# Three fields' embedding rows moved from GpSimd's gathers to single-row transfers by SyncE and ScalarE

## The edit

Three fields are left out of GpSimd's gathers instead of one: field 23 of tile 2, and fields 23 and 22 of tile 3. Each has 128 rows; SyncE issues the first 288 of these 384 transfers and ScalarE the last 96, in 24 bursts of four, each behind an `x_high` of tiles 1 to 3. The row numbers are made earlier, as byte offsets into a table for each field. SyncE issues only the first four weight loads; the others, the numeric inputs and the constants are issued by ScalarE in its own program order. VectorE's interaction sums are cut in three pieces with other work between them. In the last tile, the last chunk's turn comes after the chunk before it is done, and the two matmuls that begin layer 2's sums are put ahead of the last chunk's matmuls. Some buffers share memory so that all fits.

```diff
-LATE = 1
+
 LATE_CHUNK = CHUNKS - 2
-LATE0 = 2 * LATE_CHUNK + 2 - LATE
+LATE = [(2, 2 * LATE_CHUNK + 1), (3, 2 * LATE_CHUNK + 1), (3, 2 * LATE_CHUNK)]
+LATE_TILES = [2, 3]
+
+SP_ROWS = 2 * P + STACK
+ACT_BURST = 4
+
+ACT_CHUNK0 = CHUNKS + 5
+LATE_FIELDS = [2 * LATE_CHUNK, 2 * LATE_CHUNK + 1]
...
         def is_late(t, c):
-            return t == LAST and c == LATE_CHUNK
+            return t in LATE_TILES and c == LATE_CHUNK
 
         def slot_of(t, c):
-            return CHUNKS if is_late(t, c) else c
+            return CHUNKS + LATE_TILES.index(t) if is_late(t, c) else c
...
+        def late_numbers(eng, n0, count):
+
+            numbers = [eng.alloc_register(f"late{n}") for n in range(n0, n0 + count)]
+            eng.load(numbers, late_cols[0:1, n0:n0 + count])
+            return numbers
+
+        def late_row(eng, n, number):
+
+            i, p = n // P, n % P
+            tile, field = LATE[i]
+            a = field % 2
+            where = bass.ds(eng.snap(number, donate=True), ROW_BYTES)
+            to = g[p:p + 1, CHUNKS + LATE_TILES.index(tile), a * ROW:(a + 1) * ROW]
+            eng.dma_start(to.bitcast(U8), late_bytes[field][:, where]).then_inc(late_in[i], 16)
+            eng.free_register(number)
+
+        late_bytes = {f: late_tables[f].rearrange("v k -> (v k)").bitcast(U8).rearrange("(a b) -> a b", a=1)
+                      for f in LATE_FIELDS}
+
         @block.sync
         def _(sp):
             by_tile = x_cat.rearrange("(t p) f -> p t f", p=P)
 
-            def weight(i):
-                if i >= RING:
-
-                    sp.wait_ge(lo_made, 2 * (i - RING + 1))
-                sp.dma_start(raw[:, i % RING, :], weights[i]).then_inc(raw_in[i % RING], 16)
-
-            def numeric_stacks(k0, k1):
-
-                for k in range(k0, k1):
-                    n = NSEL0 if k == 1 else NCOLS
-                    sp.dma_start(hidden[k * STACK:k * STACK + NROWS, 0:n], numeric[:, 0:n])\
-                      .then_inc(num_in, 16)
-
             sp.dma_start(cat[:, 0, :], x_cat[0:P, :]).then_inc(cat_in[0], 16)
-            weight(0)
-            weight(1)
-            weight(2)
+            sp.dma_start(late_cols[:, :], late_cat).then_inc(late_cat_in, 16)
+            sp.dma_start(raw[:, 0, :], weights[0]).then_inc(raw_in[0], 16)
+            sp.dma_start(raw[:, 1, :], weights[1]).then_inc(raw_in[1], 16)
+            sp.dma_start(raw[:, 2, :], weights[2]).then_inc(raw_in[2], 16)
             sp.dma_start(cat[:, 1:TILES, :], by_tile[:, 1:TILES, :]).then_inc(cat_in[1], 16)
-            sp.dma_start(late_row[:, :], late_cat).then_inc(late_cat_in, 16)
-            weight(3)
-            weight(4)
-            weight(5)
-            sp.wait_ge(num_zeroed, 1)
-            numeric_stacks(0, 2)
-            weight(6)
-            numeric_stacks(2, 3)
-            weight(7)
-            sp.dma_start(consts[:, :], row_consts).then_inc(consts_in, 16)
-            numbers = [sp.alloc_register(f"late_number{i}") for i in range(STACK)]
-
-            def late_rows(first, end):
-                for n in range(first, min(end, LATE * P)):
-                    if n % STACK == 0:
-                        sp.load(numbers, late_row[0:1, n:n + STACK])
-                    a, p = 2 - LATE + n // P, n % P
-                    sp.dma_start(g[p:p + 1, CHUNKS, a * ROW:(a + 1) * ROW],
-                                 table[bass.ds(sp.snap(numbers[n % STACK]), 1), :]).then_inc(late_in, 16)
-
-            for i in range(8, ITEMS):
-                weight(i)
-            sp.wait_ge(late_ready, LATE)
-            late_rows(0, LATE * P)
+            sp.dma_start(raw[:, 3, :], weights[3]).then_inc(raw_in[3], 16)
+            sp.wait_ge(late_ready, 1)
+            for n0 in range(0, SP_ROWS, STACK):
+                for k, number in enumerate(late_numbers(sp, n0, STACK)):
+                    late_row(sp, n0 + k, number)
...
-                    for a in range(2 - LATE if late else 2):
+                    for a in range(2):
+                        if late and (t, 2 * c + a) in LATE:
+                            continue
...
+            def weight(i):
+
+                act.wait_ge(lo_made, 2 * (i - RING + 1))
+                act.dma_start(raw[:, i % RING, :], weights[i]).then_inc(raw_in[i % RING], 16)
+
+            def numeric_stacks(k0, k1):
+
+                for k in range(k0, k1):
+                    n = NSEL0 if k == 1 else NCOLS
+                    act.dma_start(hidden[k * STACK:k * STACK + NROWS, 0:n], numeric[:, 0:n])\
+                      .then_inc(num_in, 16)
...
+                weight(c + RING)
                 if c + 2 <= W1_ITEMS + 1:
                     high_part(c + 2)
+                if c == 1:
+                    act.wait_ge(num_zeroed, 1)
+                    numeric_stacks(0, 1)
+                if c == 2:
+                    numeric_stacks(1, 3)
+                if c == 4:
+                    act.dma_start(consts[:, :], row_consts).then_inc(consts_in, 16)
...
+            late = iter(range(SP_ROWS, len(LATE) * P, ACT_BURST))
+
+            def rows_by_act():
+                n0 = next(late)
+                for k, number in enumerate(late_numbers(act, n0, ACT_BURST)):
+                    late_row(act, n0 + k, number)
+
+            def chunk(t, c):
+                x_high(t, c)
+                if t * CHUNKS + c >= ACT_CHUNK0 and (t == 1 or c >= 4) and (t < LAST or c < LATE_CHUNK):
+                    rows_by_act()
+                if c % 2 or c == CHUNKS - 1:
+                    squares(t, c // 2)
...
-                    cols = slice(a * P, (a + 1) * P)
-                    dve.tensor_scalar(late_row[:, cols], late_wrap[:, cols], float(VOCAB - 1),
-                                      float((LATE0 + a) * VOCAB), ALU.min, ALU.add).then_inc(late_ready, 1)
+
+                dve.tensor_scalar(late_cols[:, :], late_wrap, float(VOCAB - 1), float(ROW_BYTES),
+                                  ALU.min, ALU.mult).then_inc(late_ready, 1)
...
-            def interactions(t):
+            def field_sums(t):
                 dve.wait_ge(summed, 2 * (t + 1) * GROUPS)
                 dve.tensor_reduce(s_vec[:, :], field_sum[:, t % 2, :, :].rearrange("p j k -> p k j"), AX.X,
                                   ALU.add).then_inc(fm_step, 1)
+
+            def all_sums(t):
                 dve.wait_ge(fm_step, 5 * t + 1)
                 dve.tensor_tensor(s_all[:, :], s_vec[:, :], num_terms[:, t, 0:ROW], ALU.add)\
                    .then_inc(fm_step, 1)
                 dve.wait_ge(squared, (t + 1) * GROUPS)
                 dve.tensor_reduce(fm_b[:, :], sq_sum[:, t % 2, :], AX.X, ALU.add).then_inc(fm_step, 1)
+
+            def interactions(t):
                 dve.wait_ge(fm_step, 5 * t + 3)
-                dve.tensor_tensor_reduce(junk_fm[:, :], s_all[:, 0:K], s_all[:, 0:K], 0.5, 0.0,
+                dve.tensor_tensor_reduce(junk_fm, s_all[:, 0:K], s_all[:, 0:K], 0.5, 0.0,
...
+            late_row_numbers()
...
-                interactions(t - 1)
+                field_sums(t - 1)
+                x_low(t, 2)
                 sums(t, 0)
-                x_low(t, 2)
                 x_low(t, 3)
-                sums(t, 1)
+                all_sums(t - 1)
                 hidden2_low(t - 1)
                 x_low(t, 4)
+                interactions(t - 1)
+                sums(t, 1)
...
+            field_sums(LAST)
+            all_sums(LAST)
...
-                    step(t, c)
+                    if t < LAST or c < CHUNKS - 2:
+                        step(t, c)
+                if t == LAST:
+
+                    layer1_a(t, CHUNKS - 2)
+                    layer1_b(t, CHUNKS - 2)
+                    turn_rows(t, CHUNKS - 1)
+                    pe.wait_ge(relu2, LAST)
+                    for acc, at in parts:
+                        pe.matmul(acc, pick, num_r[:, at:at + QUARTER], start=True, stop=False)
                 layer1_last(t)
```

More of the change, by code:

```diff
@@ L10 @@
 I32 = mybir.dt.int32
+U8 = mybir.dt.uint8
 ALU = mybir.AluOpType
@@ L17 @@
 ROW = K + 1
+ROW_BYTES = 4 * ROW
 BATCH = 512
@@ L43, with deepfm_kernel @@
 SLOTS = 3
-LATE = 1
 LATE_CHUNK = CHUNKS - 2
-LATE0 = 2 * LATE_CHUNK + 2 - LATE
+LATE = [(2, 2 * LATE_CHUNK + 1), (3, 2 * LATE_CHUNK + 1), (3, 2 * LATE_CHUNK)]
[4 more added lines that the diff above has]
+LATE_FIELDS = [2 * LATE_CHUNK, 2 * LATE_CHUNK + 1]
 def chunks_of(j):
     return 2 * j, min(2 * j + 2, CHUNKS)
-def deepfm_kernel(nc, x_cat, late_cat, table, numeric, row_consts, weights, out):
+def deepfm_kernel(nc, x_cat, late_cat, table, late_tables, numeric, row_consts, weights, out):
     with ExitStack() as ctx:
@@ L66, in deepfm_kernel @@
         cat = sb("cat", [P, TILES, FIELDS], I32)
-        wrap = sb("wrap", [P, TILES * FIELDS])
         field_base = sb("field_base", [P, TILES, FIELDS], I32)
         rows = sb("rows", [P, TILES, FIELDS], I32)
-        g = sb("g", [P, CHUNKS + 1, 2 * ROW])
-        late_row = sb("late_row", [1, LATE * P], I32)
```

(99 more changed lines are left out.)

## The computation

```python
lin = bias + x_num @ w_num + lin_cat[fid, x_cat].sum(axis=1)
vn = x_num[:, :, None] * v_num[None, :, :]
vc = v_cat[fid, x_cat]
v = jnp.concatenate([vn, vc], axis=1)
sum_v = v.sum(axis=1)
interactions = 0.5 * (sum_v * sum_v - (v * v).sum(axis=1)).sum(axis=1, keepdims=True)
deep_in = jnp.concatenate([x_num, vc.reshape(vc.shape[0], -1)], axis=1)
h = jax.nn.relu(deep_in @ W1 + b1)      # 1677 -> 1024
h = jax.nn.relu(h @ W2 + b2)            # 1024 -> 512
h = jax.nn.relu(h @ W3 + b3)            # 512 -> 256
deep_out = h @ Wo + bo
return lin + interactions + deep_out
```

## Where the time went without the edit

| | |
|---|---|
| median of 3 runs | 212.13 us (210.86 to 215.09) |
| profiled execution, its own time | 212.25 us |
| its span in the profile | 210.5 us, 2446 instructions |
| granted TensorE clock, mean | 0.886 of full speed |
| TensorE (PE) busy | 148.3 us (70%), 647 matmuls |
| VectorE (DVE) busy | 78.1 us (37%) |
| ScalarE (ACT) busy | 60.3 us (29%) |
| GpSimd (POOL) busy | 98.5 us (47%) |

### Profiler output for the unedited kernel

The page is one execution under the profiler, slowest core; times in us unless marked ns, Lnnn a source line. Parts: engine busy times, 40 slices in busy tenths (PEclk is TensorE's granted clock), DMA queues, the critical chain, the costliest instruction groups (busy, mean ns, idle before and its releaser), DMA issues.

```text
span 210.5 us, 2446 instructions
## 1 busy us (share of the span) xinstructions
PE 148.3 (70%) x647; PEld 111.0 (53%) x647; DVE 78.1 (37%) x221; ACT 60.3 (29%) x162; POOL 98.5 (47%) x110
## 2 busy tenths in 40 slices
PE   0396132049988399993299777965932999999995
PEld 0274021026666276771286555844621787877893
DVE  3252210053991557900154215302210235343543
ACT  3452030026953375300213212401110331332420
POOL 4777777533577172577173770671774440000000
PEclk9999658557999669999579999998896799999999
DMA  5988462235688272123122330121342030000000
GB/s 175 334 176 162 39 145 25 29 102 123 207 222 237 48 185 20 15 27 27 13 18 14 26 27 11 19 23 10 26 28 23 10 29 2 0 0 0 3 0 0
DMA packets 6951, 13.57 MB, mean 64 GB/s; under 512 B 2805, under 2 KB 2938, under 8 KB 6938
## 3 DMA queue, kind: packets, MB, share of 16 engines
q0 software_dynamic: 3296, 3.43, 18.3%
q1 hardware_dynamic: 3642, 9.98, 15.1%
HBM read 13.41 MB, written 0.00 MB: 64 GB/s over the span
## 4 chain that ended last, share of the span: by engine, by line
PE 43%; another core or an unknown queue 35%; DVE 6%; ACT 6%; issue 4%; DMA 3%; POOL 1%; ACTq 0%
PE acc L720 7%; PE acc L730 7%; PE acc L727 6%; DVE w_lo L468 4%; PE xt_ps L698 3%; DMA g<-in_table,rows 2%; ACT w_hi L299 2%; ACT x_hi L311 1%; PE ht_ps L690 1%; PE ht_ps L683 1%; PE acc L793 1%; PE acc L790 1%; PE acc L789 1%; PE acc L745 1%
## 5 line engine op out<-in xcount | busy, mean ns | idle before, releaser
L290 POOL DMA_INDIRECT g<-in_table,rows x103 | 97.7, 948 | 72.1 <-DVE field_sum L505 33.0
L720 PE MATMUL acc<-w_hi,x_hi 128*128 128x512 f32 x90 | 33.1, 452 | 22.0 <-ACT x_hi L311 15.8
L311 ACT ACTIVATE x_hi<-xt_ps 128x128 fp32r<-128x128 f32 x52 | 14.4, 276 | 100.6 <-remote 56.8
L496 DVE TENSOR_TENSOR x_lo<-xt_ps,x_hi 128x128 fp32r<-128x128 f32 x52 | 15.0, 288 | 70.3 <-ACT x_hi L311 54.7
L727 PE MATMUL acc<-w_lo,x_hi 128*128 128x512 f32 x90 | 35.2, 475 | 0.0
L720 PEld LDWEIGHTS acc<-w_hi,x_hi 128*128 128x128 f32 x90 | 18.0, 214 | 28.7 <-ACT x_hi L311 18.3
L730 PE MATMUL acc<-w_hi,x_lo 128*128 128x512 f32 x90 | 31.5, 434 | 0.6 <-issue 0.6
L468 DVE TENSOR_TENSOR w_lo<-raw,ht_ps 128x512 fp32r<-128x512 f32 x25 | 16.6, 683 | 22.5 <-remote 13.8
L730 PEld LDWEIGHTS acc<-w_hi,x_lo 128*128 128x128 f32 x90 | 18.5, 209 | 6.6 <-issue 1.9
L299 ACT ACTIVATE w_hi<-raw 128x1024 fp32r<-128x1024 f32 x18 | 19.0, 1054 | 5.5 <-DMA raw<-in_weights 5.3
L690 PE MATMUL ht_ps<-w_hi,ident_r 128*128 128x512 f32 x19 | 9.2, 529 | 13.4 <-DVE w_lo L468 7.0
(11 more groups left out here) (130 smaller groups left out, 175.5 us busy)
## 6 DMA issues: line engine op xcount, KB each, us to landing
raw<-in_weights SPq DMA_DIRECT2D x18, 512.0 KB
g<-in_table SPq DMA_DIRECT2D x128, 0.3 KB
g<-in_table,rows POOLq DMA_INDIRECT x103
hidden<-in_numeric SPq DMA_DIRECT2D x2, 108.1 KB
consts<-in_row_consts SPq DMA_DIRECT2D x1, 129.0 KB
hidden<-in_numeric SPq DMA_DIRECT2D x1, 100.1 KB
cat<-in_x_cat SPq DMA_DIRECT2D x1, 39.0 KB
cat<-in_x_cat SPq DMA_DIRECT2D x1, 13.0 KB, 1.6
```

Of the source, the lines that this page charges most:

```text
L290: pool.indirect_dma_start(g[:, slot_of(t, c), a * ROW:(a + 1) * ROW], None, table, bass.IndirectOffsetOnAxis(rows[:, t, 2 * c + a:2 * c + ...
L311: act.activation(x_hi[:, n % SLOTS, :], xt(n), ACT.Copy).then_inc(xhi_done, 1)
L496: dve.tensor_tensor(x_lo[:, n % SLOTS, :], xt(n), x_hi[:, n % SLOTS, :].bitcast(F32), ALU.subtract).then_inc(xlo_done, 1)
L720: pe.matmul(acc[:, :], x_hi[:, n % SLOTS, :], w_hi[:, c, w], start=(c == 0), stop=False)
```

## Timing with the edit

The changed kernel took 227.5 us (median of 10 runs, 223.5 to 231.3) against 212.3 us before (median of 10): a ratio of 1.061 with a 95% interval of 1.053 to 1.068. It is slower by 6%, and above the range of the prediction.

What follows compares the result with a forecast made beforehand. GpSimd's 103 gathers were taken to set the pace, then TensorE to the end. Gathers (2.5 us) and split sums (1 to 2), with loads nothing and the tail some 0.3 either way, made about 4: 212.1 - 4 = 208 us, range 198 to 225.

Steps and rivals of the forecast that it cites:

- Two gathers fewer: GpSimd's chain: two gathers removed save 2.5 us, counted nearly whole because they stand ahead of the smooth last stretch.
- The split sums: VectorE: a 1.85 us block leaves the front of the field sums GpSimd waits for, twice; counted 1 to 2 us.
- The loads on ScalarE: The weights' issues move to ScalarE under the same condition on the low parts; counted as nothing.
- SyncE must do 0.63 us a row: SyncE's 288 rows, from near 10 us, the last wanted near 190 us, need 0.63 us each; taken as just enough.
- ScalarE's bursts: ScalarE's 24 bursts of four cost 1.6 us each at the free rate, but mostly fall where it stands still anyway.
- The strongest way to be slower: 288 rows at 0.8 us take 232 us, tile 1 and 2 bursts 3 to 4 us: about 228 us; over 2% slower 0.32.

Runs made afterwards that it cites:

- the exact twin: The changed kernel with only the last tile's field 23 by rows (128 by SyncE from 6 us, none by ScalarE): 212.2 us, 0.995 of the kernel before.

## Looking back

### Why the prediction was wrong

The forecast was 208 us, 4 us less than before. Measured were 227.5 us against 212.3 (medians), a ratio of 1.061 (1.053 to 1.068).

The main cause: the single-row transfers that took over from two gathers. The step that failed is their price: the sum counted the rows at nothing as long as they came in time, and it was some 14 us: with 256 more rows and two gathers fewer the ratio is 1.061 instead of 0.995, the rest of the program being the same. Two runs show it, one for each engine. With 128 spare rows issued by SyncE, for nothing and with no wait added ahead of the last store, a kernel took 222.0 us where one with 128 rows alone took 214.4: 7.6 us, or 0.06 us a row, nearly all of it lost before the gathers ended. (The two differ also in the tile whose field came by rows, and each ran four times; the exact twin took 212.2 us at another time.) And with ScalarE's 96 rows and SyncE's last 32 taken out of the changed kernel, for one more gather, it took 1.034 of the kernel before (1.013 to 1.054) instead of 1.061, and the last tile 28.0 us instead of 33.3. With one field by SyncE, no rows by ScalarE and everything else of the change kept, it took 0.994 to 0.995 of the kernel before: the rest of the change can't be told from nothing.

Step by step:

1. *Two gathers fewer are 2.5 us of GpSimd's chain, and count nearly whole.* This gain didn't come. There are two fewer, 101 instead of 103, but the last one starts at 176.0 us instead of 170.5, since GpSimd's idle time grew from 72.1 to 79.3 us. Gathers wait until the buffers of the tile before have been turned, squared and summed, so whatever holds up ScalarE and VectorE holds up GpSimd too. What two gathers fewer are worth with no rows in their place, no run shows.

2. *The split sums take 1 to 2 us away.* Not shown: with the sums split, the tail reordered and the loads on ScalarE, but 128 rows for the last tile as in the kernel before, the ratio was 0.994 with an interval of 0.977 to 1.011, or 0.995 (0.988 to 1.002) when the rows began early. A gain of 1 to 2 us is 0.5 to 0.9% and lies inside both. GpSimd's wait behind the field sums, which it should have shortened, was 33.0 us before, and 29.1 and 33.3 us in these two.

3. *The loads on ScalarE count as nothing.* This held, by the same runs, as far as their intervals go.

4. *SyncE must do 0.63 us a row and just manages.* It did 0.67 us (192.97 us for 288 rows) and issued the last at 199.2 us, 7 us before TensorE turned that chunk (206.26 us). So the question that the prediction put about these rows, whether they come in time, was answered rightly, and it was the wrong question. It took SyncE to be an engine beside the path whose only risk is to be late. The spare rows show what it left out: rows that nobody waits for made the kernel 7.6 us slower.

5. *ScalarE's bursts cost 1.6 us each, but mostly fall where it stands still anyway.* The price was right, the place was not. A burst of four took 1.44 to 1.52 us in the last tile. Seven of the 24 stand there, after the gathers, where TensorE sets the pace and a high part is wanted every 1.5 to 2 us; there a burst together with the squares spread two high parts 2.62 us apart, where the kernel before has 1.51. The last tile lasted 33.3 us, and 28.0 with the bursts taken out. At its end TensorE waited 1.75 us for the last four rows, which ScalarE had issued at 203.75 us. Nor were the others free: with all 96 rows in bursts of six in tiles 1 and 2 the last tile fell to 28.5 us, but it began 2.9 us later, and the whole took 1.043 of the kernel before. One way is seen: ScalarE's squares stand behind the bursts, and gathers wait for the squares, 4.7 us before, 7.9 in the changed kernel, 14.1 with bursts of six.

6. *The strongest way to be slower: rows keep their 0.8 us, bursts take 3 to 4 us, the last tile waits, 228 us.* The time is the measured one, the way only in part: rows took 0.67 us, ScalarE's bursts in tiles 1 and 2 mostly took 1.4 to 1.8 us, and the wait at the end was 1.75 us, for ScalarE's rows, not SyncE's. That 228 us was met is luck.

What stays open is how SyncE's rows hold up the other engines. The volume is small: 128 more rows are 256 packets more on SyncE's queue (1386 to 1642, in two kernels that differ by 128 rows of SyncE). What the trace shows is the other direction: gathers hold up SyncE's instructions, many of which then take some 0.7 us. In the changed kernel the register move ahead of each row and the row's issue look like this beside gathers (14 to 40 us) and after them (185 to 199 us; the view of one source line, duration ns min/median/max):

```profile
L240 SPq MOVE g<-in_late_table x11: 690/698/1396, 14.5 to 38.4; - x11
L240 SPq DMA_DIRECT2D g<-in_late_table x11: 14/700/717, 16.0 to 39.1; - x11
```

```profile
L240 SPq DMA_DIRECT2D g<-in_late_table x36: 227/228/273, 185.0 to 198.9; - x36
L240 SPq MOVE g<-in_late_table x35: 29/29/29, 185.3 to 198.8; - x35
```

A register move takes 698 ns instead of 29. The gathers' pauses show the same in the middle of the kernel. GpSimd's gather of 62.34 us is followed by the next at 70.24; in that pause (65.4 to 70 us) SyncE issued 15 rows in 4.7 us, and in the stretch of gathers ahead of it (50.6 to 65.1 us) 12 rows in 13.4 us:

```profile
70.24 0.94 POOL L292 DMA_INDIRECT g<-in_table,rows  x1 [6.95 <-DVE field_sum L532]
L240 SPq DMA_DIRECT2D g<-in_late_table x15: 221/228/228, 65.3 to 69.8; - x15
L240 SPq MOVE g<-in_late_table x14: 29/29/29, 65.5 to 69.7; - x14
```

```profile
L240 SPq DMA_DIRECT2D g<-in_late_table x12: 3/17/723, 50.4 to 63.8; - x12
L240 SPq MOVE g<-in_late_table x12: 5/20/1382, 51.0 to 64.5; - x12
```

In that stretch of gathers, the second pair of lines, half of the instructions take 20 ns or less and some 0.7 to 1.4 us, so that a row takes 1.1 us. That the same thing holds up ScalarE fits its idle times that end by "remote" or "issue", but isn't shown; these don't grow with SyncE's rows either: from 121 to 170 us those by "remote" are 16.5 us with the spare rows and 21.7 in the kernel with 128 rows, which issued none after 109 us. GpSimd's wait behind VectorE's field sums is what is longer there, 16.1 us against 8.5. Reloading of instructions is not what slows SyncE from 14 to 40 us: all of the changed kernel's 17 instruction packets (12 on queue 14, 5 on queue 8) come after 51 us, so none lies between 14 and 40 us. The Trainium skill ("Runtime: NRT & Kernel Launch", "Instruction fetch mechanics") says that instructions are fetched in blocks of 256 and that the cost of crossing from one to the next is mostly hidden; the trace agrees in so far as that stretch holds none of the 17 packets. One run also doesn't fit a plain count of rows: with the older form of rows, 128 of them between 34.7 and 148.5 us, and the loads on ScalarE, the kernel took 1.033 of the kernel before, where the newer form with 128 rows between 6 and 109 us took 0.995. The older form has one more recorded instruction for each row (2446 against 2318 in all), but no run took that apart from the rest. And the costs don't add up: beside 128 rows of SyncE the bursts (with 32 more rows of SyncE) cost 8.5 to 10.5 us by the two fastest runs of four, beside 256 rows 2.7%, or some 6 us.

### What to carry to other kernels

Work handed to an "idle" engine isn't free because nothing waits for its result: issue it once more for nothing, as here with 128 spare rows, and see what the whole pays before counting on the move. A piece taken off an engine that waits much for the others (GpSimd here) need not shorten anything: with two gathers fewer the last one came 5.5 us later, because the waits grew. Put issues into a shared program order by the gap that is free at that place, not by the engine's mean load: 1.5 us fit nowhere in a stretch with a high part every 1.5 us.

### What the runs showed of the hardware

While GpSimd issued gathers back to back (14 to 40 us of the changed kernel), a register move on SyncE took 698 ns instead of 29, and the issue of one row 700 ns instead of 228 (medians, against 185 to 199 us, without gathers). A row then took 2.2 us (23.87 us for 11) instead of 0.39 (14.08 us for 36); in a pause of the gathers at 65 to 70 us it took 0.3 us, in the stretch of gathers ahead of that 1.1 us. Beside gathers ScalarE stood still for 2 to 10 us at a time in tiles 1 and 2 of the kernel before, without a releaser that the profile knows; it did so with and without SyncE's rows.
